# Cross-attention and mixture-of-experts layer: the down product split into high and low parts, and the order of the tail of a step

### What is the reference?

```python
# x (64, 64, 256), ctx (64, 64, 64), all float32
x = x + cross_attention(layernorm(x), ctx, ctx, Wc, bc)   # 16 heads of 16, 4 key groups, 64 keys
h = layernorm(x)
logits = h @ gate_weight.T                                # 32 experts
top_val, top_idx = top_k(softmax(logits), 8)
top_val = top_val / sum(top_val)
w_tg = einsum('tk,tkg->tg', top_val, one_hot(merge_groups[top_idx], 8))
gate, up = split(einsum('th,goh->tgo', h, gate_up_proj[dominant_experts]), 2)   # 8 x (96 + 96)
act = silu(gate) * up
y = einsum('tgi,ghi->tgh', act, down_proj[dominant_experts])
x = x + einsum('tg,tgh->th', w_tg, y)
```

### What was edited?

The down weights and the transposed inner activations are kept in a high and a low part of type float32r, and each of the six down products becomes three. ScalarE writes the high part, VectorE subtracts it for the low part. The two halves of the inner transposes go to different banks, `B[1]` and `B[0]`; the transposes of the reciprocals leave `B[0]` for the upper half of bank `A[0]` and come after the products with the values and the transposes for the next pair. Pieces 2 and 3 of the up product come in one run, and both halves of the down product behind them. On ScalarE the exponential of the router comes after the copies for the next pair, on VectorE piece 3 of the gated product comes ahead of the final addition.

```diff
--- before.py
+++ after.py
...
         CTX = sb("CTX", [P, PAIRS, DK])
         WU_hi = sb("WU_hi", [P, KC, UW], F32R)
         WU_lo = sb("WU_lo", [P, KC, UW], F32R)
-        DNT = sb("DNT", [P, FC, D])
+        DN_hi = sb("DN_hi", [P, FC, D], F32R)
+        DN_lo = sb("DN_lo", [P, FC, D], F32R)
         WCT = sb("WCT", [P, 2, D])
         BC = sb("BC", [P, D])
         ident = sb("ident", [P, P])
...
         GW = sb("GW", [P, FI])
         AU = sb("AU", [P, FI])
         AW = sb("AW", [P, FI])
-        AT = sb("AT", [P, FC, P])
+        AT_hi = sb("AT_hi", [P, FC, P], F32R)
+        AT_lo = sb("AT_lo", [P, FC, P], F32R)
 
 
         A = stack.enter_context(nc.psum_tensor("A", [P, NG, 512], F32))
...
                 cols = slice(OFF[j], OFF[j] + PCOL)
                 units.append(("gu", (j, k), WU_hi[:, k, cols], WU_lo[:, k, cols], PCOL))
         for c in range(FC):
-            units.append(("dn", c, DNT[:, c, 0:P], DNT[:, c, P:D], D))
+            units.append(("dn", c, DN_hi[:, c, :], DN_lo[:, c, :], D))
         NU = len(units)
         NGU = 3 + PIECES * KC
         PREP_BANKS = [U[0], U[1], B[1]]
...
                 pe.wait_ge(probs, 2 * p + b + 1)
                 if b == 1:
                     pe.wait_ge(pt_ready, 2 * p + 1)
-                elif not isinstance(p, int) or p > 0:
-                    pe.wait_ge(rt_ready, p)
+                elif not isinstance(p, int) or p >= 4:
+                    pe.wait_ge(a_lo, 2 * p - 6)
+                elif p > 0:
+                    pe.wait_ge(pt_ready, 2 * p)
                 for g in range(NG):
                     m = pe.transpose(B[0][:, g * P:(g + 1) * P], PR[:, b, g * P:(g + 1) * P], ident[:, :])
                 m.then_inc(p_t, 1)
...
 
             def inner_t(q, n):
                 pe.wait_ge(aw_ready, 2 * q + n + 1)
-                if n == 1:
-                    pe.wait_ge(a_ready, 2 * q + 1)
                 for c in range(FC // 2):
                     cc = n * (FC // 2) + c
-                    m = pe.transpose(B[1][:, c * P:(c + 1) * P], AW[:, cc * P:(cc + 1) * P], ident[:, :])
+                    m = pe.transpose(B[1 - n][:, c * P:(c + 1) * P], AW[:, cc * P:(cc + 1) * P], ident[:, :])
                 m.then_inc(a_t, 1)
 
             def down_half(q, n):
-                pe.wait_ge(a_ready, 2 * q + n + 1)
+                pe.wait_ge(a_lo, 2 * q + n + 1)
                 o = A[:, 2, 0:D]
                 for c in range(n * (FC // 2), (n + 1) * (FC // 2)):
-                    m = pe.matmul(o, AT[:, c, :], DNT[:, c, :], start=(c == 0), stop=(c == FC - 1))
+                    pe.matmul(o, AT_hi[:, c, :], DN_hi[:, c, :], start=(c == 0), stop=False)
+                    pe.matmul(o, AT_hi[:, c, :], DN_lo[:, c, :], start=False, stop=False)
+                    m = pe.matmul(o, AT_lo[:, c, :], DN_hi[:, c, :], start=False, stop=(c == FC - 1))
                 if n == 1:
                     m.then_inc(down_done, 1)
 
...
                 if u is not None:
                     up_piece(u, 1)
                 if d is not None:
+                    if v is not None:
+                        pe.wait_ge(pt_ready, 2 * v + 2)
                     inner_t(d, 1)
-                if v is not None:
-                    pe.wait_ge(rb_ready, v + 1)
-                    pe.wait_ge(pt_ready, 2 * v + 2)
-                    for hp in range(2):
-                        mm = pe.transpose(B[0][:, hp * P:(hp + 1) * P], RB[:, hp, :, :].rearrange("p h d -> p (h d)"), ident[:, :])
-                    mm.then_inc(r_t, 1)
                 if s is not None:
                     pe.wait_ge(sub_ready, 2 * s + 1)
                 if v is not None:
...
                 if nxt is not None:
                     q_both(nxt)
                     k_both(nxt)
+                if v is not None:
+                    pe.wait_ge(rb_ready, v + 1)
+                    for hp in range(2):
+                        mm = pe.transpose(A[:, 0, D + hp * P:D + (hp + 1) * P], RB[:, hp, :, :].rearrange("p h d -> p (h d)"), ident[:, :])
+                    mm.then_inc(r_t, 1)
+                if u is not None:
+                    up_piece(u, 2)
+                    up_piece(u, 3)
                 if d is not None:
                     if s is not None:
                         pe.wait_ge(sub_ready, 2 * s + 2)
                     down_half(d, 0)
-                if u is not None:
-                    up_piece(u, 2)
-                if d is not None:
                     down_half(d, 1)
-                if u is not None:
-                    up_piece(u, 3)
                 if m is not None:
                     pe.wait_ge(xn2_ready, m + 1)
                     if u is not None:
...
                     if first(v, 0):
                         pe.wait_ge(prep_lo, NGU)
                     if d is not None:
-                        pe.wait_ge(a_ready, 2 * d + 2)
+                        pe.wait_ge(a_lo, 2 * d + 2)
                     acc = B[1][:, 0:D]
                     for h2 in range(2):
                         mm = pe.matmul(acc, ON[:, h2, :, :].rearrange("p b t -> p (b t)"), WCT[:, h2, :],
...
             def inner_hi(q, n):
                 act.wait_ge(a_t, 2 * q + n + 1)
                 w = FC // 2
-                act.activation(AT[:, n * w:(n + 1) * w, :].rearrange("p c t -> p (c t)"), B[1][:, 0:w * P],
-                               ACT.Copy).then_inc(a_ready, 1)
+                act.activation(AT_hi[:, n * w:(n + 1) * w, :].rearrange("p c t -> p (c t)"), B[1 - n][:, 0:w * P],
+                               ACT.Copy).then_inc(a_hi, 1)
 
             def prepare(place):
                 for n in place:
                     act.wait_ge(prep_t, n + 1)
-                    src = unit_bank(n)[:, 0:P] if units[n][0] in ("wc", "dn") else unit_bank(n)
+                    src = unit_bank(n)[:, 0:P] if units[n][0] == "wc" else unit_bank(n)
                     act.activation(units[n][2], src, ACT.Copy).then_inc(prep_hi, 1)
 
             def step(ld, ln, nxt, s, v, m, u, d, prep):
...
                     exps(s, 1)
                 if d is not None:
                     inner_hi(d, 1)
-                if u is not None:
-                    act.wait_ge(ntop_ready, u + 1)
-                    act.activation(EX[:, :], LG[:, :], ACT.Exp, bias=ntop[:, 0:1]).then_inc(ex_ready, 1)
                 prepare(prep[1])
-                if v is not None:
-                    act.wait_ge(r_t, v + 1)
-                    act.activation(RT[:, :], B[0][:, 0:2 * P], ACT.Copy).then_inc(rt_ready, 1)
                 if nxt is not None:
                     q_evac(nxt)
                     k_evac(nxt)
+                if v is not None:
+                    act.wait_ge(r_t, v + 1)
+                    act.activation(RT[:, :], A[:, 0, D:2 * D], ACT.Copy).then_inc(rt_ready, 1)
+                if u is not None:
+                    act.wait_ge(ntop_ready, u + 1)
+                    act.activation(EX[:, :], LG[:, :], ACT.Exp, bias=ntop[:, 0:1]).then_inc(ex_ready, 1)
                 if u is not None:
                     tanh(u, 2)
                 if u is not None:
...
                 dve.scalar_tensor_tensor(out=AU[:, j * PW:(j + 1) * PW], in0=TH[:, j % 2, :], scalar=1.0,
                                          in1=U[j % 2][:, PW:PCOL], op0=ALU.add, op1=ALU.mult).then_inc(au_ready, 1)
 
+            def inner_lo(q, n):
+                w = FC // 2
+                dve.wait_ge(a_hi, 2 * q + n + 1)
+                dve.tensor_tensor(AT_lo[:, n * w:(n + 1) * w, :].rearrange("p c t -> p (c t)"), B[1 - n][:, 0:w * P],
+                                  AT_hi[:, n * w:(n + 1) * w, :].rearrange("p c t -> p (c t)").bitcast(F32),
+                                  ALU.subtract).then_inc(a_lo, 1)
+
             def prepare(place):
                 for n in place:
                     dve.wait_ge(prep_hi, n + 1)
-                    if units[n][0] in ("wc", "dn"):
+                    if units[n][0] == "wc":
                         dve.tensor_copy(units[n][3], unit_bank(n)[:, P:D]).then_inc(prep_lo, 1)
                     else:
                         dve.tensor_tensor(units[n][3], unit_bank(n), units[n][2].bitcast(F32), ALU.subtract).then_inc(prep_lo, 1)
...
                     alone(dve)
                     dve.wait_ge(lg_ready, u + 1)
                     dve.max(top8[:, :], LG[:, :]).then_inc(top_ready, 1)
+                if d is not None:
+                    inner_lo(d, 0)
                 if streamed(ln):
                     dve.wait_ge(x_in, 16 * (ln - EARLY + 1))
                 if first(ln, 2):
...
                                              op0=ALU.is_equal, op1=ALU.mult).then_inc(sel_ready, 1)
                 if s is not None:
                     prob_rec(s, 0)
+                if d is not None:
+                    inner_lo(d, 1)
                 if v is not None:
                     dve.wait_ge(pv_done, v + 1)
                     dve.wait_ge(rt_ready, v + 1)
...
```

(20 more changed lines are left out.)

### What does the profiler show before the change?

How to read it: one execution, slowest core, us unless ns; L and a number is a source line. 1 busy time by engine, 2 the same in 40 slices (tenths; PEclk the granted TensorE clock), 3 DMA queues, 4 the chain that set the end, 5 groups by cost and what they waited for, 6 DMA issues and landing times.

```text
span 411.0 us, 12114 instructions
## 1 busy us (share of the span) xinstructions
PE 386.7 (94%) x3538; PEld 339.9 (83%) x3538; DVE 312.9 (76%) x1074; ACT 217.9 (53%) x658; POOL 229.1 (56%) x339
## 2 busy tenths in 40 slices
PE   1777799999999999999999999999999999999985
PEld 1654698888988898888988988888988988889884
DVE  2877788787777888787777888887778888775541
ACT  2644555565555556565556556555556556554331
POOL 3412465666655555666655556666655556645443
PEclk9988999999999999999999999999999999999999
DMA  7721101111111111111111111111111101001000
GB/s 184 170 46 26 25 11 33 32 32 35 35 35 35 19 22 35 32 32 35 35 35 35 19 22 35 32 33 35 35 35 31 23 8 21 17 19 19 15 13 26
DMA packets 54868, 14.57 MB, mean 35 GB/s; under 512 B 44962, under 2 KB 54850, under 8 KB 54850
## 3 DMA queue, kind: packets, MB, share of 16 engines
q1 hardware_dynamic: 52130, 13.65, 15.3%
q10 hardware_dynamic: 2720, 0.71, 0.8%
HBM read 10.14 MB, written 4.19 MB: 35 GB/s over the span
## 4 chain that ended last, share of the span: by engine, by line
PE 89%; DVE 5%; ACT 2%; issue 2%; POOL 1%; DMA 1%; POOLq 0%; DVEq 0%; ACTq 0%
PE A L401 20%; PE U L383 12%; PE U L384 11%; PE U L385 11%; PE B L360 7%; PE B L500 7%; PE A L350 5%; PE B L394 5%; PE A L369 4%; PE A L333 3%; PE U L490 2%; PE B L463 2%; PE A L339 1%; DMA X<-in_x 1%; PE U L428 1%
## 5 line engine op out<-in xcount | busy, mean ns | idle before, releaser
L546 ACT ACTIVATE GT<-U 128x192 f32<-128x192 f32 x128 | 43.0, 336 | 142.2 <-PE U L385 142.2
L383 PE MATMUL U<-WU_hi,X_hi 128*128 128x384 f32 (+1 forms) x256 | 105.5, 412 | 1.5 <-DVE X_lo L754 1.5
L401 PE MATMUL A<-DNT,AT 128*128 128x256 f32 x384 | 93.4, 380 | 0.0
L384 PE MATMUL U<-WU_lo,X_hi 128*128 128x384 f32 (+1 forms) x256 | 87.5, 342 | 0.0
L385 PE MATMUL U<-WU_hi,X_lo 128*128 128x384 f32 (+1 forms) x256 | 87.4, 341 | 0.0
L815 POOL TENSOR_TENSOR GW<-GT,WG 128x384 f32<-128x384 f32 x64 | 53.0, 828 | 49.7 <-DVE WG L746 47.0
L781 POOL TENSOR_TENSOR rs<-ag,half 128x1 f32<-128x1 f32 x64 | 35.2, 550 | 76.0 <-DVE ag L614 76.0
L401 PEld LDWEIGHTS A<-DNT,AT 128*128 128x128 f32 x384 | 69.8, 190 | 7.1 <-issue 0.2
L819 POOL TENSOR_TENSOR AW<-AU,GW 128x384 f32<-128x384 f32 x64 | 64.4, 1006 | 7.5 <-DVE AU L658 1.8
L383 PEld LDWEIGHTS U<-WU_hi,X_hi 128*128 128x128 f32 x256 | 48.5, 189 | 9.0 <-DVE AU L658 3.9
L539 ACT ACTIVATE PT<-B 128x512 f32<-128x512 f32 x64 | 38.8, 607 | 25.0 <-PE B L360 25.0
(11 more groups left out here) (76 smaller groups left out, 666.8 us busy)
## 6 DMA issues: line engine op xcount, KB each, us to landing
out<-X SPq DMA_DIRECT2D x32, 128.0 KB, 1.7
X<-in_x SPq DMA_DIRECT2D x28, 128.0 KB, 2.1
VB<-in_ctx SPq DMA_DIRECT2D x128, 16.0 KB, 2.2
GU_raw<-in_L_ffn_gate_up_proj SPq DMA_DIRECT2D x8, 192.0 KB, 4.2
CTX<-in_ctx SPq DMA_DIRECT2D x28, 32.0 KB, 1.8
DN_raw<-in_L_ffn_down_proj SPq DMA_DIRECT2D x8, 96.0 KB, 2.5
X<-in_x ACTq DMA_DIRECT2D x1, 256.0 KB, 3.0
WC_raw<-in_L_xattn_Wc ACTq DMA_DIRECT2D x4, 64.0 KB, 4.4
```

What stands on the lines that cost most here:

```text
L383: pe.matmul(o, X2_hi[:, k, :], WU_hi[:, k, cols], start=(k == 0), stop=False)
L384: pe.matmul(o, X2_hi[:, k, :], WU_lo[:, k, cols], start=False, stop=False)
L401: m = pe.matmul(o, AT[:, c, :], DNT[:, c, :], start=(c == 0), stop=(c == FC - 1))
L546: act.activation(GT[:, j * PW:(j + 1) * PW], U[j % 2][:, 0:PW], ACT.Copy).then_inc(gate_ready, 1)
```

### How long did it take before?

| | before |
|---|---|
| time, median of 3 (range) | 412.12 us (411.92 to 412.84) |
| the profiled execution's own time | 412.76 us |
| its span | 411.0 us |
| granted TensorE clock, mean | 0.991 |
| TensorE busy | 386.7 us, 94% |
| VectorE busy | 312.9 us, 76% |
| ScalarE busy | 217.9 us, 53% |
| GpSimd busy | 229.1 us, 56% |
| chain that ended last | PE 89%, DVE 5%, ACT 2%, issue 2%, POOL 1%, DMA 1% |

### What happened to the run time?

Run time went down by 1.1%.

| | before | after |
|---|---|---|
| time, median of 4 | 412.48 us | 408.23 us (407.11 to 409.77) |
| ratio, 95% interval | | 0.9892 (0.9865 to 0.9919) |
| span of the profiled execution | 411.0 us | 406.4 us |
| granted TensorE clock, mean | 0.991 | 0.987 |
| VectorE busy | 312.9 us, 76% | 345.3 us, 85% |

What follows compares the result with a forecast made beforehand. TensorE was taken as the limit, 11.58 us a step. Saving 0.44 us less 0.08 us gives 0.36 us net, over some 30 steps 10.8 us, less about 0.5 us for preparation: 402 us, range 398 to 409 us.

Steps and rivals of the forecast that it cites:

- TensorE is the limit of the repeated step: In the repeated step TensorE's chain of waits runs without a gap and sets the step of 11.58 us.
- 18 products at 0.12 us save 0.44 us a step: Down product on TensorE: 18 products of 256 columns take 2.16 us instead of 2.6 us a step.
- The subtractions cost VectorE 1.1 us a step: Two subtractions of 384 elements a step on VectorE, about 0.55 us each, 1.1 us together.
- It should fit, since the waits of VectorE are of the kind that work put ahead of them fills: VectorE's new work, 10.6 us of an 11.15 us step, fills waits such as 1.3 us before X's low part.
- 0.08 us taken back a step: Allowance of 0.08 us a step for VectorE's later final addition and ScalarE's later router exponential, leaving 0.36 us net.
- The other products stay, only their order moves: TensorE's products other than the down product stay and only change order; no cost was put on this.
- the longer preparation of the down weights: Preparing the down weights takes longer, about 0.5 us off the total gain.
- The way to slower that was named: VectorE keeps its 1.3 us wait behind 10.6 us of work: step 11.9 us, time 422 us; chance of slower 0.11.

### Why the time came out at less than half the forecast gain

The forecast was 402 us, 10 us less than before; 408.2 us were measured, 4.3 us less. That this lies just inside the range given, 398 to 409 us, is owed to the width of the range, not to the working behind it. The main cause is a wait of TensorE for a PSUM bank, 0.26 us in each step of the loop.

**TensorE is the limit of the repeated step: right for the kernel before.** The step was 11.59 us without a gap on TensorE. In the changed kernel TensorE alone no longer sets it, as the step that failed shows.

**18 products at 0.12 us save 0.44 us a step: right.** They take 0.118 us each, 2.12 us in all against 2.59 us, so 0.47 us are saved. By the Trainium skill, "FP8 and Floating Point Precision", section "TensorE Precision Notes", a true float32 product takes four passes through the array. The trace comes near that: 0.43 us for one float32 product is 3.7 times the 0.118 us of one of type float32r.

**The subtractions cost VectorE 1.1 us a step: right.** They take 0.51 to 0.54 us each, 1.05 us together, and VectorE's work is 10.5 us a step.

**"It should fit, since the waits of VectorE are of the kind that work put ahead of them fills", 0.08 us taken back a step: wrong, and this is the step that failed.** The two waits did shrink, from 1.3 us to 0.36 us before the low part of X and from 0.5 us to nothing before the group sums. But 0.35 us of the 0.47 us a step were lost, not 0.08, a price that no row stood behind. The forecast asked whether VectorE has room in a step, and named two things that might come late, its final addition and the router's exponential. TensorE never waited for the final addition, and the exponential changed nothing while the subtractions were there. TensorE waited for a bank: the transposes of the second norm go to `U[0]`, which VectorE frees by reading piece 2 of the up product, and in VectorE's queue that stands behind both subtractions. That wait is the main cause: the transposes take 0.44 us with 0.04 us ahead of them instead of 0.22 us, 0.26 us a step. It closes a ring with ScalarE's copy, for which VectorE itself then waits 0.35 us, so the step was 11.47 us and not the 11.21 us that it takes without this wait.

The runs show it. With these transposes in another bank and all the work kept, the step was 11.21 us and the time 401.1 us, 2.9% under before, although VectorE was busy 93% of the time in the loop. With the two subtractions left out and the bank kept, the kernel took 406.2 us and a step 11.34 us: half of the wait stays, because the exponential of the router, moved later on ScalarE, then makes the same piece 2 late. With the subtractions left out and the exponential early again, it took 402.8 us and 11.21 us. With the exponential early but the subtractions in place, it took 408.6 us, no change. So the subtractions are what holds the bank in the changed kernel, and the late exponential would hold it half as long without them.

**"The other products stay, only their order moves", at no price: wrong by a small amount.** The second inner transposes share `B[0]` with the transposes of the probabilities and wait for ScalarE's copy of those, 0.06 us a step in the changed kernel. With the new order alone and the float32 product the kernel took 415.0 us, 0.56% more than before. Yet the order is needed: with the new product and the new banks in the old order it took 414.1 us. TensorE then waited 0.26 us a step for the second subtraction ahead of its second down half, and VectorE idled 0.96 us a step for the copy.

The sum by what was measured: 11.59 - 0.47 + 0.06 + 0.26 = 11.44 us, against 11.47 us measured. The 27 steps from the scores at 51.05 us to those at 363.91 us before, and from 51.57 to 360.44 us after, gained 4.0 us in all; the start lost 0.5 us, the size forecast for the longer preparation of the down weights, and the end gained 1.1 us, together 4.6 us of the profiled span. The way to slower that was named, VectorE keeping its wait of 1.3 us behind its new work, with a step of 11.9 us, didn't come: 0.36 us of the wait stayed.

### What carries over to other kernels?

When work is added to an engine that is not the limit, its busy share doesn't tell the price. Look in its queue for the operation that frees a buffer which the limiting engine needs next, and count what is put ahead of it. If that buffer's next content comes back to the same engine, it is a ring, and moving that content to another bank can be worth more than taking work away: here the bank gave 7 us, and leaving the two subtractions out 2 us.

### What did the runs show of the hardware that was not expected?

TensorE's products of type float32r at 256 columns with new weights each time follow each other at 0.118 us and those at 384 columns at 0.176 us, with a granted clock of 1.00: no sign of the weight load, though its record lasts 0.19 us. The removal of 1.05 us of VectorE's work a step gave 0.13 us, and the removal of one wait, with no work less, 0.26 us.
